# A feed-forward part with two buffers for its turned chunks, halves, activations and accumulators

## The chip, the cores and the metric

The kernel runs on one core of a Trainium2 chip. The metric is the device time of one execution in microseconds (us). The median of three timed runs of the kernel before is 804.09 us (803.25 to 804.28). TensorE is called PE in the profile, VectorE DVE, ScalarE ACT, GpSimd POOL and SyncE SP; PEld is PE's weight load.

## The reference, cut to what matters

The program is two transformer blocks over 16 sequences of 128 tokens with 128 features. The change lies in the first block's feed-forward part alone:

```python
x = x + _L0_xattn_ref(_layernorm(x, axis=-1), ctx_1024, ctx_1024, ...)
x = x + _L0_ffn_ref(_layernorm(x, axis=-1), ...)      # the part that is changed
x = x + _L1_xattn_ref(_layernorm(x, axis=-1), ctx_1024, ...)
x = x + _L1_ffn_ref(_layernorm(x, axis=-1), ...)
return x

def _L0_ffn_ref(x, ...):                # x: 16*128 tokens, 128 features
    residual = x
    h = (x - mu) * rsqrt(var + EPS) * ln_gamma + ln_beta
    y = silu(hf @ w1 + fc1_bias)        # w1: 128 x 512
    z = y @ w2 + fc2_bias               # w2: 512 x 128
    return residual + 0.5 * z.reshape(residual.shape)
```

What is added to x is 0.5 * z with the normalised input as the residual; x is normalised once outside and once inside the part, so each token has two scale factors (`rstd` and `rstd2`).

## The kernel before, in words

The program is a sequence of blocks, and every engine has its own instruction list in each. A block ends when all engines have reached its end: first attention, `feed_forward`, `second_attention`, `mixture`. Within a block the engines are held together by semaphores (`wait_ge`, and `at_least`, which is the same wait, left out where its value is zero or less).

`feed_forward` takes the 2048 tokens in four chunks of 512 (`CHUNKS` = 4, c = 0 to 3; `CH` = 4 tiles of 128 tokens each). The stages of one chunk, with the names that the prediction uses:

- LN(c), DVE, `layer_norms` (L1045, L1050): four operations write the once normalised rows to `n1`, four more the twice normalised ones to `n2`. `n2` has one buffer, so the second four wait until PE has turned the chunk before.
- T(c), PE, `transpose_in` (L979): four matmuls against the identity turn `n2` into PSUM `psH`.
- `scale_h`(c), ACT (L1019): gamma and beta, from `psH` to `h`.
- `split_h`(c), DVE (L1056, L1057): `h` is split in two halves, `hT[:, 0]` and `hT[:, 1]`.
- U(c), PE, `up` (L988 to L990): four groups of three matmuls of 512 columns into the four banks of `psY`.
- `silu`(c), ACT (L1027): four activations from `psY` to `y`.
- D(c), PE, `down` (L997): 32 matmuls of 128 columns into `psZ`.
- `residual`(c), DVE (L1062, L1065, L1068, L1070): four steps that end in the new `x` and its statistics.

The order is written out by hand for each engine. PE runs T0 U0 T1 U1 and then T2 D0 U2, T3 D1 U3, D2, D3. DVE puts between these stages the row statistics of the last four tiles (`late.moments`, `late.finish`, `turn_to_second`, `second_step`) and, before the last two residuals, those of the first eight tiles for the next block (`next_early.finish`). With one `psH`, T(c) waits for `scale_h`(c-1). With one `hT`, `split_h`(c) waits for U(c-1). With one `y`, `silu`(c) waits for D(c-1). With one `psZ`, D(c) waits for the first operation of `residual`(c-1). SP meanwhile issues loads of weights and the fills and key placements of the next block (`load_experts`, `blank_blocks`), which depend on nothing that PE, ACT or DVE do in this block. In the next block POOL waits for those fills (`pool.wait_ge(blank, 48)`, ahead of L1271), and places the queries (L1276) when DVE has written `s_q1T`.

Of the kernel before, what the change touches and what calls it, by code (L numbers as in the profile page):

```python
# [18 lines left out]
ALU = mybir.AluOpType  # L19
ACT = mybir.ActivationFunctionType  # L20
F32 = mybir.dt.float32
# [6 lines left out]
P = 128  # L28
# [6 lines left out]
def at_least(engine, semaphore, value):  # L35

    if not (isinstance(value, int) and value <= 0):
        engine.wait_ge(semaphore, value)
# [906 lines left out]
def feed_forward(nc, m):  # L945

    B, D = m.x.shape[1], m.x.shape[2]
    CH, N = 4, 4 * P
    CHUNKS = B // CH
    FT = m.w2f.shape[1]  # L950
    with ExitStack() as ctx:
        sb = lambda name, shape, dt=F32: ctx.enter_context(nc.sbuf_tensor(name, shape, dt))
        sem = lambda name: ctx.enter_context(nc.semaphore(name))
        n1 = sb("f_n1", [P, CHUNKS, CH, D])
        n2 = sb("f_n2", [P, CH, D])
        h = sb("f_h", [P, N])
        hT = sb("f_hT", [P, 2, N], F32R)
        y = sb("f_y", [P, FT, N])
        z = sb("f_z", [P, CH, D])
        b2h = sb("f_b2h", [P, D])  # L960
        psH = ctx.enter_context(nc.psum_tensor("psH", [P, N], F32))
        psY = ctx.enter_context(nc.psum_tensor("psY", [P, FT, N], F32))
        psZ = ctx.enter_context(nc.psum_tensor("psZ", [P, N], F32))
        n2_ready, h_full, h_copied, hT_ready = sem("f_n2_ready"), sem("f_h_full"), sem("f_h_copied"), sem("f_hT_ready")
        y_full, y_ready, z_full, z_read, chained = sem("f_y_full"), sem("f_y_ready"), sem("f_z_full"), sem("f_z_read"), sem("f_chained")
        with nc.Block() as block:
            @block.sync
            def _(sp):
                m.load_experts(sp)
                m.blank_blocks(sp)  # L970

            @block.tensor
            def _(pe):
                def transpose_in(c):

                    at_least(pe, h_copied, c)
                    pe.wait_ge(n2_ready, c + 1)
                    for t in range(CH):
                        last = pe.transpose(psH[:, t * P:(t + 1) * P], n2[:, t, :], m.ident[:])  # L979
                    last.then_inc(h_full, 1)  # L980

                def up(c):
                    pe.wait_ge(hT_ready, c + 1)
                    for f in range(FT):

                        at_least(pe, y_ready, (c - 1) * FT + f + 1)
                        lh, ll = m.w1f[:, 0, f * P:(f + 1) * P], m.w1f[:, 1, f * P:(f + 1) * P]
                        pe.matmul(psY[:, f, :], lh, hT[:, 0, :], start=True, stop=False)  # L988
                        pe.matmul(psY[:, f, :], lh, hT[:, 1, :], start=False, stop=False)
                        pe.matmul(psY[:, f, :], ll, hT[:, 0, :], start=False, stop=True).then_inc(y_full, 1)  # L990

                def down(c):
                    at_least(pe, z_read, c)
                    pe.wait_ge(y_ready, (c + 1) * FT)
                    for t in range(CH):
                        for f in range(FT):
                            last = pe.matmul(psZ[:, t * P:(t + 1) * P], y[:, f, t * P:(t + 1) * P], m.w2f[:, f, :],  # L997
                                             start=f == 0, stop=f == FT - 1)
                    last.then_inc(z_full, 1)


                transpose_in(0)
                up(0)
                transpose_in(1)
                up(1)
                for c in range(CHUNKS - 2):
                    transpose_in(c + 2)
                    down(c)
                    up(c + 2)
                down(CHUNKS - 2)  # L1010
                down(CHUNKS - 1)

            @block.scalar
            def _(act):
                def scale_h(c):
                    act.wait_ge(h_full, c + 1)

                    at_least(act, hT_ready, c)
                    act.activation(h[:], psH[:], ACT.Identity, scale=m.cols[:, m.gamma:m.gamma + 1],  # L1019
                                   bias=m.cols[:, m.beta:m.beta + 1]).then_inc(h_copied, 1)  # L1020

                def silu(c):
                    for f in range(FT):
                        act.wait_ge(y_full, c * FT + f + 1)

                        at_least(act, z_full, c)
                        act.activation(y[:, f, :], psY[:, f, :], ACT.Silu,  # L1027
                                       bias=m.cols[:, m.f1_bias + f:m.f1_bias + f + 1]).then_inc(y_ready, 1)

                scale_h(0)  # L1030
                scale_h(1)
                for c in range(CHUNKS - 2):
                    silu(c)
                    scale_h(c + 2)
                silu(CHUNKS - 2)
                silu(CHUNKS - 1)

            @block.vector
            def _(dve):
                chain = Chain(dve, chained)  # L1040

                def layer_norms(c):
                    for t in range(CH):
                        i = c * CH + t
                        chain.add(dve.tensor_scalar(n1[:, c, t, :], m.x[:, bass.ds(i, 1), :].rearrange("p a d -> p (a d)"),  # L1045
                                                    m.mean_var[:, bass.ds(i, 1), 0], m.rstd[:, bass.ds(i, 1)], ALU.subtract, ALU.mult))
                    chain.wait()
                    at_least(dve, h_full, c)
                    for t in range(CH):
                        last = dve.tensor_scalar(n2[:, t, :], n1[:, c, t, :], m.rstd2[:, bass.ds(c * CH + t, 1)], None, ALU.mult)  # L1050
                    last.then_inc(n2_ready, 1)

                def split_h(c):
                    dve.wait_ge(h_copied, c + 1)
                    at_least(dve, y_full, c * FT)
                    chain.add(dve.tensor_copy(hT[:, 0, :], h[:])).wait()  # L1056
                    dve.tensor_tensor(hT[:, 1, :], h[:], hT[:, 0, :].bitcast(F32), ALU.subtract).then_inc(hT_ready, 1)  # L1057

                def residual(c):
                    dve.wait_ge(z_full, c + 1)  # L1060
                    dst = m.x[:, bass.ds(c * CH, CH), :]
                    ins = dve.scalar_tensor_tensor(z[:, :, :], psZ[:].rearrange("p (t d) -> p t d", t=CH), 0.5, n1[:, c, :, :],  # L1062
                                                   ALU.mult, ALU.add)
                    ins.then_inc(z_read, 1)
                    chain.add(dve.tensor_tensor(dst, dst, b2h[:].rearrange("p (t d) -> p t d", t=1).to_broadcast([P, CH, D]), ALU.add))  # L1065
                    chain.wait()
                    dve.wait_ge(z_read, c + 1)
                    chain.add(dve.tensor_tensor(dst, dst, z[:, :, :], ALU.add)).wait()  # L1068
                    for t in range(CH):
                        last = dve.bn_stats(m.stats[:, bass.ds(c * CH + t, 1), :].rearrange("p a s -> p (a s)"),  # L1070
                                            m.x[:, bass.ds(c * CH + t, 1), :].rearrange("p a d -> p (a d)"))
                    chain.add(last)

                chain.add(dve.tensor_scalar(b2h[:], m.b2_bc[:], 0.5, None, ALU.mult))
                late, next_early = RowStatistics(dve, chain, m, EARLY, B), RowStatistics(dve, chain, m, 0, 2 * CH)
                layer_norms(0)
                split_h(0)
                layer_norms(1)
                late.moments(EARLY, B)
                late.finish()  # L1080
                split_h(1)
                layer_norms(2)
                late.turn_to_second()
                late.second_step()
                split_h(2)
                late.second_step()
                late.second_step()
                layer_norms(3)
                residual(0)
                split_h(3)  # L1090
                residual(1)

                chain.wait()
                next_early.finish()
                residual(2)
                residual(3)
                assert CHUNKS == 4
# [1109 lines left out]
```

## Time and profile before

| what | value |
|---|---|
| median of three runs | 804.09 us |
| profiled execution, its time | 808.04 us |
| its span | 806.3 us |
| mean granted TensorE clock | 0.91 of full speed |
| PE busy, share of the span | 665.3 us, 83% |
| DVE busy, share of the span | 489.3 us, 61% |
| ACT busy, share of the span | 348.9 us, 43% |
| feed-forward part, first to last DVE operation | 411.27 to 460.38 us |

The busy shares are means over four blocks that have different limits; the changed part is 49 us of the 806. Its own timeline is what matters, so the rows below are taken from that stretch. In a timeline row the first number is the start in us from the start of the span, the second the duration, and the bracket gives the engine's idle time before the row and what ended it. The PE clock of a stretch is a share of 2.4 GHz: 0.50 is 1.2 GHz.

### The profile page before, as it was taken

Reading aid. Unit: us, or ns where it says so; the run is one execution under the profiler, and the core shown is the slowest. Engines: PE = TensorE matmul, PEld = TensorE weight load, DVE = VectorE, ACT = ScalarE, POOL = GpSimd, SP = SyncE. Lnnn points to the kernel's source line nnn. Section 1 sums busy time; section 2 is a strip of 40 time slices with the busy share of each in tenths; the row PEclk is TensorE's granted clock in tenths of the full one; section 3 lists DMA queues with packets and bytes.
Section 4 is the critical chain, followed back from the end, with each engine's and each line's share of the span. In section 5 each row is a group of like instructions: output and inputs, shape, how many; then the busy total and the mean of one; then the engine's idle time right before and its main releaser. Section 6 shows DMA issues by size and latency. Waiting matters only on the chain. (4 is left out here: it accounts for less than half of the span.)

```text
span 806.3 us, 15810 instructions
## 1 busy us (share of the span) xinstructions
PE 665.3 (83%) x5534; PEld 554.1 (69%) x5534; DVE 489.3 (61%) x1333; ACT 348.9 (43%) x975; POOL 270.4 (34%) x280
## 2 busy tenths in 40 slices
PE   5697798989999999988568658999956893899985
PEld 5585677878777777876457535666636883788875
DVE  5677665666656666666857548877777531434343
ACT  2455455555656556564304135565531230444320
POOL 3055365332333333333200063534400473000473
PEclk8989898999999999999779859999975797799998
DMA  9200200000000000000056313434310002051144
GB/s 288 84 15 2 73 2 1 7 0 7 0 7 0 7 0 0 0 0 1 1 164 160 89 43 82 96 87 98 76 54 1 26 22 73 12 178 43 47 74 54
DMA packets 52588, 39.72 MB, mean 49 GB/s; under 512 B 4710, under 2 KB 46700, under 8 KB 52543
## 3 DMA queue, kind: packets, MB, share of 16 engines
q1 hardware_dynamic: 47278, 29.65, 13.2%
q0 software_dynamic: 4688, 8.24, 5.2%
q10 hardware_dynamic: 576, 1.25, 0.4%
q8 instruction: 26, 0.43, 0.2%
q14 instruction: 20, 0.16, 0.1%
HBM read 18.63 MB, written 5.77 MB: 30 GB/s over the span
## 5 line engine op out<-in xcount | busy, mean ns | idle before, releaser
L380 POOL TENSOR_TENSOR probs<-probs,rec 128x1024 f32<-128x1024 f32 x64 | 121.1, 1893 | 244.1 <-DVE rec L817 244.1
L465 ACT ACTIVATE probs<-psS,nmx 128x256 f32<-128x256 f32 x256 | 118.0, 473 | 121.0 <-DVE nmx L808 121.0
L808 DVE TENSOR_REDUCE nmx<-psS 128x4 f32<-128x1024 f32 x64 | 78.1, 1221 | 25.1 <-PE psS L600 24.7
L2163 DVE TENSOR_TENSOR m_a<-m_s,m_psU 128x256 f32<-128x256 f32 (+1 forms) x96 | 42.2, 443 | 67.6 <-ACT m_s L1976 67.5
L1976 ACT ACTIVATE m_s<-m_psG 128x256 f32<-128x256 f32 (+1 forms) x96 | 38.6, 402 | 94.8 <-PE m_psU L1888 94.8
L611 PE MATMUL psT<-ident,probs 128*128 128x128 f32 x512 | 72.2, 288 | 6.5 <-POOL probs L380 6.5
L600 PE MATMUL psS<-k,q 64*128 64x256 f32 x512 | 75.5, 416 | 0.0
L611 PEld LDWEIGHTS psT<-ident,probs 128*128 128x128 f32 x512 | 61.7, 149 | 8.4 <-POOL probs L380 8.3
L627 PE MATMUL psM<-probs,v 128*64 128x128 f32 x512 | 55.1, 294 | 9.5 <-ACT probs L475 9.5
L813 DVE COPY probs<-psT 128x512 f32<-128x512 f32 x64 | 44.1, 690 | 29.3 <-PE psT L611 29.3
L1880 POOL DMA_INDIRECT k1T<-expert_out,m_slot x32 | 31.0, 968 | 88.6 <-DMA expert_out<-m_eo 79.1
L475 ACT COPY probs<-psT 128x512 f32<-128x512 f32 x64 | 37.6, 587 | 49.0 <-PE psT L611 49.0
L600 PEld LDWEIGHTS psS<-k,q 64*128 64x128 f32 x512 | 46.0, 194 | 14.6 <-issue 7.0
L465 ACT ACTIVATION_READ_ACCUMULATOR probs<-psS,nmx 128x1 f32 x256 | 52.1, 203 | 0.0
L627 PE MATMUL psM<-probs,mv 128*64 128x128 f32 x512 | 51.8, 281 | 0.0
L627 PEld LDWEIGHTS psM<-probs,v 128*64 128x64 f32 x512 | 30.3, 141 | 30.4 <-issue 29.6
L1543 DVE TENSOR_REDUCE s_nmx<-s_psS 128x4 f32<-128x512 f32 x64 | 41.1, 685 | 14.1 <-PE s_psS L1333 14.1
L1482 ACT ACTIVATE s_pT<-s_psE 128x512 f32<-128x512 f32 x64 | 37.5, 598 | 25.1 <-PE s_psE L1356 24.7
L1874 POOL DMA_INDIRECT gathered<-m_u,m_slot x32 | 31.5, 984 | 45.2 <-DVE m_slot L2110 35.7
L1276 POOL DMA_DIRECT2D s_q_blocks<-s_q1T x64 | 37.4, 590 | 10.1 <-DVE s_q1T L1536 9.6
L1886 PE MATMUL m_psG<-m_uT,sgu 128*128 128x256 f32 x64 | 22.9, 358 | 16.2 <-DVE m_a L2163 16.2
L770 DVE TENSOR_SCALAR k<-psM,cols 128x256 f32<-128x256 f32 x64 | 27.9, 477 | 10.9 <-PE psM L536 10.9
(272 smaller groups left out, 1681.5 us busy)
## 6 DMA issues: line engine op xcount, KB each, us to landing
s_kc<-k1T SPq DMA_DIRECT2D x16, 256.0 KB
s_k_blocks<-k1T SPq DMA_DIRECT2D x64, 48.0 KB
s_q_blocks<-s_q1T POOLq DMA_DIRECT2D x64, 48.0 KB, 2.2
sgu_raw<-in_L_ffn_rg SPq DMA_DIRECT2D x8, 256.0 KB, 3.2
sgu_raw<-in_L_ffn_ru SPq DMA_DIRECT2D x8, 256.0 KB, 3.9
rd<-in_L_ffn_rd SPq DMA_DIRECT2D x8, 256.0 KB, 4.3
s_k_blocks<-zeros SPq DMA_DIRECT2D x1, 2048.0 KB, 13.8
s_q_blocks<-zeros SPq DMA_DIRECT2D x1, 2048.0 KB, 10.2
```

The source lines that it names most:

```text
L380: pool.tensor_tensor(part, part, rec[:, unit, :].rearrange("p (h k) -> p h k", k=1).to_broadcast([P, 4, 256]), ALU.mult).then_inc(probs_sc ...
L465: last = act.activation(pr[:, unit, r, i, :], psS[:, unit, r, 256 * i:256 * i + 256], ACT.Exp, bias=nmx[:, unit, h:h + 1], accum_out=total ...
L475: act.copy(pT[:, g % 2, 1, :, :], psT[:, 1, :].rearrange("p (t s) -> p t s", t=4)).then_inc(pT_ready[1], 1)
L600: last = pe.matmul(psS[:, unit, r, 256 * i:256 * i + 256], q[OWN[r], m, b * S:(b + 1) * S], k[OWN[r], m, keys, :], start=i == 0, stop=True ...
L611: last = pe.transpose(psT[:, r, c * P:(c + 1) * P], pr[:, unit, r, i, kt * P:(kt + 1) * P], ident[:])
L627: last = pe.matmul(psM[OWN[part], bank, i * S:(i + 1) * S], values, pT[:, unit, part, 2 * i + kt, :], start=kt == 0, stop=kt == 1)
L808: dve.tensor_reduce(nmx[:, unit, :], psS[:, unit, :, :].rearrange("p r (i k) -> p (r i) k", i=2), AX_X, ALU.max, negate=True).then_inc(max ...
L813: dve.tensor_copy(pT[:, unit, 0, :, :], psT[:, 0, :].rearrange("p (t s) -> p t s", t=4)).then_inc(pT_ready[0], 1)
L1482: act.activation(pT[:, j, :], psE[:, j % 2, :], ACT.Exp).then_inc(probs_ready, 1)
L1543: dve.tensor_reduce(nmx[:, b, j, :], psS[:, j % 2, :].rearrange("p (t k) -> p t k", t=G), AX_X, ALU.max, negate=True).then_inc(max_ready, 1)
L1976: act.activation(s[:, k % 2, 0:n], psG[:, k % 2, 0:n], ACT.Silu).then_inc(s_ready, 1)
L2163: dve.tensor_tensor(dst, s[:, k % 2, 0:n], psU[:, k % 2, 0:n], ALU.mult).then_inc(a_ready, 1)
```

## The change

`hT`, `y`, `psH` and `psZ` get a second buffer, chosen by `c % 2`, and the waits that guarded the single buffers look one chunk further back. `h`, `n2`, `z` and the four banks of `psY` stay as they are. T1 is issued before U0 and LN1 before `split_h`(0). On ACT `silu`(1) comes before `scale_h`(2), `silu`(2) before `scale_h`(3), and a silu of one column on data that is at hand is issued first. On DVE `split_h`(1) now comes before the statistics of the last four tiles, and `split_h`(3) before `residual`(0).

```diff
-        hT = sb("f_hT", [P, 2, N], F32R)
-        y = sb("f_y", [P, FT, N])
+        hT = sb("f_hT", [P, 2, 2, N], F32R)
+        y = sb("f_y", [P, 2, FT, N])
-        psH = ctx.enter_context(nc.psum_tensor("psH", [P, N], F32))
+        psH = ctx.enter_context(nc.psum_tensor("psH", [P, 2, N], F32))
-        psZ = ctx.enter_context(nc.psum_tensor("psZ", [P, N], F32))
+        psZ = ctx.enter_context(nc.psum_tensor("psZ", [P, 2, N], F32))
...
-                    at_least(pe, h_copied, c)
+                    at_least(pe, h_copied, c - 1)
...
-                    at_least(pe, z_read, c)
+                    at_least(pe, z_read, c - 1)
...
                 transpose_in(0)
+                transpose_in(1)
                 up(0)
-                transpose_in(1)
                 up(1)
+                transpose_in(2)
                 for c in range(CHUNKS - 2):
-                    transpose_in(c + 2)
                     down(c)
                     up(c + 2)
+                    if c == 0:
+                        transpose_in(3)
...
-                        at_least(act, z_full, c)
-                        act.activation(y[:, f, :], psY[:, f, :], ACT.Silu,
+                        at_least(act, z_full, c - 1)
+                        act.activation(y[:, c % 2, f, :], psY[:, f, :], ACT.Silu,
...
+                act.activation(y[:, 0, 0, 0:1], m.cols[:, 0:1], ACT.Silu)
                 scale_h(0)
                 scale_h(1)
-                for c in range(CHUNKS - 2):
+                silu(0)
+                for c in range(1, CHUNKS - 1):
                     silu(c)
-                    scale_h(c + 2)
-                silu(CHUNKS - 2)
+                    scale_h(c + 1)
                 silu(CHUNKS - 1)
...
-                    at_least(dve, y_full, c * FT)
-                    chain.add(dve.tensor_copy(hT[:, 0, :], h[:])).wait()
+                    at_least(dve, y_full, (c - 1) * FT)
+                    chain.add(dve.tensor_copy(hT[:, c % 2, 0, :], h[:])).wait()
...
                 layer_norms(0)
+                layer_norms(1)
                 split_h(0)
-                layer_norms(1)
+                split_h(1)
                 late.moments(EARLY, B)
                 late.finish()
-                split_h(1)
                 layer_norms(2)
...
                 layer_norms(3)
+                split_h(3)
                 residual(0)
-                split_h(3)
                 residual(1)
```

On PE at the start of the part (- before, + after) the four matmuls L979 are a T, and a group of L988, L989 and L990 is a quarter of a U:

```order
 L972 UNCONDITIONAL_BRANCH
-L979 MATMUL psH<-ident,f_n 128x128 x4
-L988 MATMUL psY<-f_hT,w1f 128x512
-L989 MATMUL psY<-f_hT,w1f 128x512
-L990 MATMUL psY<-f_hT,w1f 128x512
...
-L979 MATMUL psH<-ident,f_n 128x128 x4
+L979 MATMUL psH<-ident,f_n 128x128 x8
+L988 MATMUL psY<-f_hT,w1f 128x512
+L989 MATMUL psY<-f_hT,w1f 128x512
+L990 MATMUL psY<-f_hT,w1f 128x512
```

T1 stood behind the whole of U0 and now stands ahead of it. That is PE's only move.

On ACT over the whole part (L1019 becomes L1021, the scaling; L1027 becomes L1029, the silu; L1032 is the new silu of one column):

```order
-L1019 ACTIVATE f_h<-psH,cols 128x512 x2
-L1027 ACT_TABLE_LOAD
-L1027 ACTIVATE f_y<-psY,cols 128x512 x4
-L1019 ACTIVATE f_h<-psH,cols 128x512
-L1027 ACTIVATE f_y<-psY,cols 128x512 x4
...
+L1032 ACT_TABLE_LOAD
+L1032 ACTIVATE f_y<-cols 128x1
+L1021 ACTIVATE f_h<-psH,cols 128x512 x2
+L1029 ACTIVATE f_y<-psY,cols 128x512 x8
+L1021 ACTIVATE f_h<-psH,cols 128x512
+L1029 ACTIVATE f_y<-psY,cols 128x512 x4
```

The one table load moves ahead of both scalings, and two chunks of silu stand ahead of the third scaling.

On DVE at the start of the part, in the kernel before (LN0, `split_h`(0), LN1, then the statistics):

```order
L1045 TENSOR_SCALAR f_n<-x,mean_var,rstd 128x128 x4
L1050 TENSOR_SCALAR f_n<-f_n,rstd 128x128 x4
L1056 CAST f_hT<-f_h 128x512
L1057 TENSOR_TENSOR f_hT<-f_h,f_hT 128x512
L1045 TENSOR_SCALAR f_n<-x,mean_var,rstd 128x128 x4
L1050 TENSOR_SCALAR f_n<-f_n,rstd 128x128 x4
L104 BN_STATS stats<-x 128x6 x4
```

and in the changed one (L1048 and L1053 are the two halves of LN, L1059 and L1060 are `split_h`):

```order
L1048 TENSOR_SCALAR f_n<-x,mean_var,rstd 128x128 x4
L1053 TENSOR_SCALAR f_n<-f_n,rstd 128x128 x4
L1048 TENSOR_SCALAR f_n<-x,mean_var,rstd 128x128 x4
L1053 TENSOR_SCALAR f_n<-f_n,rstd 128x128 x4
L1059 CAST f_hT<-f_h 128x512
L1060 TENSOR_TENSOR f_hT<-f_h,f_hT 128x512
L1059 CAST f_hT<-f_h 128x512
L1060 TENSOR_TENSOR f_hT<-f_h,f_hT 128x512
L104 BN_STATS stats<-x 128x6 x4
```

LN1 moved ahead of the first split, and the second split ahead of the statistics.

## Rows read from the trace of the kernel before

**Rows 1.** Stretches, busy us and count of each engine, PE clock, DMA share, GB/s
```profile
416.20:421.90 5.70, 5.70 (x14) 4.43 (x15) 5.16 (x29) 0.00 (x0) 0.00 (x0) 0.50 1.06 298
421.90:425.30 3.40, 0.45 (x4) 0.23 (x3) 2.35 (x8) 2.88 (x4) 0.00 (x0) 0.98 1.20 291
425.30:429.70 4.40, 4.39 (x12) 3.44 (x13) 2.42 (x14) 1.60 (x3) 0.00 (x0) 0.61 0.30 76
429.70:449.30 19.60, 17.74 (x129) 16.17 (x127) 14.24 (x57) 6.41 (x10) 0.00 (x0) 1.00 0.77 199
452.00:457.40 5.40, 5.40 (x32) 5.23 (x32) 0.35 (x2) 0.00 (x0) 0.00 (x0) 0.68 0.00 0
```

**Rows 2.** Timeline of PE: start us, duration us, idle before and its releaser
```profile
416.20 0.80 PE L988 MATMUL psY<-f_hT,w1f 128*128 128x512 f32 x1 [2.06 <-DVE f_hT L1057]
...
421.49 0.86 PE L979 MATMUL psH<-ident,f_n 128*128 128x128 f32 x4
425.31 0.66 PE L988 MATMUL psY<-f_hT,w1f 128*128 128x512 f32 x1 [2.96 <-ACT f_y L1027]
...
430.17 3.74 PE L997 MATMUL psZ<-w2f,f_y 128*128 128x128 f32 x32
...
442.76 0.47 PE L988 MATMUL psY<-f_hT,w1f 128*128 128x512 f32 x1 [0.93 <-ACT f_y L1027]
...
445.58 3.73 PE L997 MATMUL psZ<-w2f,f_y 128*128 128x128 f32 x32
451.98 5.44 PE L997 MATMUL psZ<-w2f,f_y 128*128 128x128 f32 x32 [2.67 <-ACT f_y L1027]
```

**Rows 3.** Timeline of ACT
```profile
414.19 0.78 ACT L1019 ACTIVATE f_h<-psH,cols 128x512 f32<-128x512 f32 x1 [12.65 <-PE psH L979]
...
423.18 1.28 ACT L1027 ACT_TABLE_LOAD   x1
424.48 2.42 ACT L1027 ACTIVATE f_y<-psY,cols 128x512 f32<-128x512 f32 x4
...
441.93 2.42 ACT L1027 ACTIVATE f_y<-psY,cols 128x512 f32<-128x512 f32 x4 [2.85 <-PE psZ L997]
```

**Rows 4.** Timeline of DVE
```profile
411.42 1.11 DVE L1045 TENSOR_SCALAR f_n<-x,mean_var,rstd 128x128 f32<-128x128 f32 x4
412.56 0.87 DVE L1050 TENSOR_SCALAR f_n<-f_n,rstd 128x128 f32<-128x128 f32 x4
...
415.46 0.69 DVE L1057 TENSOR_TENSOR f_hT<-f_h,f_hT 128x512 fp32r<-128x512 f32 x1
...
418.00 0.87 DVE L104 BATCH_NORM_STATS2 stats<-x 128x6 f32<-128x128 f32 x4
...
422.12 0.16 DVE L85 TENSOR_TENSOR rstd<-rstd,root_tmp 128x4 f32<-128x4 f32 x1
...
426.26 0.36 DVE L122 TENSOR_TENSOR mean_var<-mean_var,rstd 128x4 f32<-128x4 f32 x2
...
444.82 0.64 DVE L109 BATCH_NORM_AGGREGATE mean_var<-stats 128x2 f32<-128x6 f32 x8
...
448.34 0.17 DVE L85 TENSOR_TENSOR rstd<-rstd,root_tmp 128x8 f32<-128x8 f32 x1
...
457.46 0.69 DVE L1062 SCALAR_TENSOR_TENSOR f_z<-psZ,f_n 128x512 f32<-128x512 f32 x1 [5.11 <-PE psZ L997]
...
459.51 0.87 DVE L1070 BATCH_NORM_STATS2 stats<-x 128x6 f32<-128x128 f32 x4
460.70 0.82 DVE L1522 TENSOR_SCALAR s_xs<-x,mean_var,rstd 128x128 f32<-128x128 f32 x2 [0.32 <-PEq L966]
```

**Rows 5.** Last fill for the next block: SP's timeline, its landing, then POOL's timeline
```profile
437.63 5.97 SPq L1169 DMA_DIRECT2D s_v_wide<-ones  x1
...
s_v_wide<-ones SPq DMA_DIRECT2D x1, 1024.0 KB, 14.0
...
471.00 4.74 POOL L1276 DMA_DIRECT2D s_q_blocks<-s_q1T  x8 [9.56 <-DVE s_q1T L1536]
```

More of the change, by code:

```diff
@@ L974, in transpose_in @@
                 def transpose_in(c):
-                    at_least(pe, h_copied, c)
+                    at_least(pe, h_copied, c - 1)
                     pe.wait_ge(n2_ready, c + 1)
                     for t in range(CH):
-                        last = pe.transpose(psH[:, t * P:(t + 1) * P], n2[:, t, :], m.ident[:])
+                        last = pe.transpose(psH[:, c % 2, t * P:(t + 1) * P], n2[:, t, :], m.ident[:])
                     last.then_inc(h_full, 1)
@@ L987, in up @@
                         lh, ll = m.w1f[:, 0, f * P:(f + 1) * P], m.w1f[:, 1, f * P:(f + 1) * P]
-                        pe.matmul(psY[:, f, :], lh, hT[:, 0, :], start=True, stop=False)
-                        pe.matmul(psY[:, f, :], lh, hT[:, 1, :], start=False, stop=False)
-                        pe.matmul(psY[:, f, :], ll, hT[:, 0, :], start=False, stop=True).then_inc(y_full, 1)
+                        pe.matmul(psY[:, f, :], lh, hT[:, c % 2, 0, :], start=True, stop=False)
+                        pe.matmul(psY[:, f, :], lh, hT[:, c % 2, 1, :], start=False, stop=False)
+                        pe.matmul(psY[:, f, :], ll, hT[:, c % 2, 0, :], start=False, stop=True).then_inc(y_full, 1)
                 def down(c):
-                    at_least(pe, z_read, c)
+                    at_least(pe, z_read, c - 1)
                     pe.wait_ge(y_ready, (c + 1) * FT)
@@ L996, in down @@
                         for f in range(FT):
-                            last = pe.matmul(psZ[:, t * P:(t + 1) * P], y[:, f, t * P:(t + 1) * P], m.w2f[:, f, :],
+                            last = pe.matmul(psZ[:, c % 2, t * P:(t + 1) * P], y[:, c % 2, f, t * P:(t + 1) * P], m.w2f[:, f, :],
                                              start=f == 0, stop=f == FT - 1)
@@ L1018, in scale_h @@
                     at_least(act, hT_ready, c)
-                    act.activation(h[:], psH[:], ACT.Identity, scale=m.cols[:, m.gamma:m.gamma + 1],
+                    act.activation(h[:], psH[:, c % 2, :], ACT.Identity, scale=m.cols[:, m.gamma:m.gamma + 1],
                                    bias=m.cols[:, m.beta:m.beta + 1]).then_inc(h_copied, 1)
@@ L1054, in split_h @@
                     dve.wait_ge(h_copied, c + 1)
-                    at_least(dve, y_full, c * FT)
-                    chain.add(dve.tensor_copy(hT[:, 0, :], h[:])).wait()
-                    dve.tensor_tensor(hT[:, 1, :], h[:], hT[:, 0, :].bitcast(F32), ALU.subtract).then_inc(hT_ready, 1)
+                    at_least(dve, y_full, (c - 1) * FT)
+                    chain.add(dve.tensor_copy(hT[:, c % 2, 0, :], h[:])).wait()
+                    dve.tensor_tensor(hT[:, c % 2, 1, :], h[:], hT[:, c % 2, 0, :].bitcast(F32), ALU.subtract).then_inc(hT_ready, 1)
                 def residual(c):
@@ L1061, in residual @@
                     dst = m.x[:, bass.ds(c * CH, CH), :]
-                    ins = dve.scalar_tensor_tensor(z[:, :, :], psZ[:].rearrange("p (t d) -> p t d", t=CH), 0.5, n1[:, c, :, :],
+                    ins = dve.scalar_tensor_tensor(z[:, :, :], psZ[:, c % 2, :].rearrange("p (t d) -> p t d", t=CH), 0.5, n1[:, c, :, :],
                                                    ALU.mult, ALU.add)
```

## The prediction, made before the changed kernel ran

> **What bounds the part now.** I read the timeline of PE through the feed-forward part first, because its matmuls are the largest work there, then ACT's and DVE's timelines at the places where PE is idle, then the granted clock of the same stretches, and last the transfers that the next block needs. The part runs from 411.3 us to the end of DVE's last statistics, 459.51 + 0.87 = 460.38 us; the next block's first DVE operation starts 0.32 us later [rows 4].
>
> PE's row has four holes behind its first U [rows 2]. 2.96 us before U1: T1 sat behind U0, so the second scaling, the table load and the first silu came only then [rows 3]. Twice 0.93 us, before U2 and U3, the same pattern a chunk apart: silu of the chunk before had to wait 2.85 us for D to finish with the single `y` [rows 3], and U needs the first of those silus. 2.67 us before D3, since silu of chunk 3 stood behind D2. Sum 2.96 + 0.93 + 0.93 + 2.67 = 7.5 us.
>
> The clock comes on top. U0 and T1 run at 0.50 of full speed (1.2 GHz). The clock rose as they ended, was spent on the hole (0.98 granted, PE busy 0.45 of 3.40 us) and fell again, so that most of U1 is slow (0.61). From 429.7 to 449.3 it is 1.00. D3, behind its own hole, is at 0.68 [rows 1]. What that costs: U1 takes from 425.31 to where T2 starts, and T2 is 0.43 us at full clock (half of the 0.86 of T1), so U1 is 430.17 - 0.43 - 425.31 = 4.4 us against 445.58 - 442.76 = 2.8 us at full clock, 1.6 us. D3 takes 5.4 instead of 3.7 us, 1.7 us [rows 2].
>
> **The change, part by part.** I build the new timeline from the old durations, in the profiled execution's own time.
>
> Start. LN is 1.11 + 0.87 us with 0.03 between them [rows 4]. LN1 follows LN0 directly: 413.43 to 415.45, its second half free to start once T0 is done, which it is when ACT starts scaling at 414.19 [rows 3]. The first split (cast 0.46 including its gap, then 0.69) started at 415.00 and ended at 416.15; it now waits for DVE and ends at 416.6. So U0 starts 0.45 to 0.5 us late, at 416.7. In exchange T1 runs at 415.5 to 416.2 in what was a hole of 2.06 us before U0, and its 0.86 us behind U0 vanish.
>
> ACT. Its idle time of 12.65 us ahead of the first scaling holds the start of the block at 411.2 [rows 3]. A load of 1.28 us and a silu of one column, which I put at 0.3 us (bounds 0 and the 0.69 us of a DVE operation of 512 columns; between them nothing changes), end at 412.8, with 1.4 us in hand. If that cover were gone it would cost at most what it took before. Row first: the load takes 1.28 us and silu starts 0.02 us behind it; the scaling ends at the load's start [rows 3]. *ScalarE: Activation LUTs*, section "What ACT_TABLE_LOAD costs", in the Trainium skill gives about 1.28 us for the load and about 1.38 us more for a drain, 2.66 us a switch. By the page the load would leave the start with nothing in hand; this trace shows no drain, and the measurement decides.
>
> Second chunk. `h` stays single, so the second scaling waits for the first split: 416.7 to 417.5, and the second split ends at 418.65. U0 at half clock lasts 421.49 - 416.20 = 5.3 us [rows 2], to 422.0. U1 needs the split (3 us early) and the first silu, which can follow the first group of U0 at 418.1. Silu needs 2.42 us for four, less than U0, so it ends 0.9 us behind U0. U1 follows U0 without a hole: 422.0 to 424.8 if the clock rises where it rose before.
>
> Third chunk. DVE's statistics took from 418.00 to 422.28 [rows 4], 4.28 us, now from 418.65 to 422.93. LN2 then ends at 424.95. T2 waits 0.2 us for it: 425.0 to 425.4. D0 takes 3.74 us, to 429.2. The third scaling stands behind the second silus (they end at 425.7) and is done at 426.5. DVE has `turn_to_second` and one step to do first: two operations in 0.36 us and seven of 0.20 us (`next_early.finish` below takes 3.69 us, of which the aggregates 0.68 with their gap, and the fifteen small operations behind them the rest, 0.20 each), together 1.8 us, to 426.8. The split ends at 427.9, 1.3 us before U2 wants it. U2: 429.2 to 432.0.
>
> Fourth chunk. Eight small steps (1.6 us) and LN3 (2.0 us) end at 431.6. T3 runs 432.0 to 432.4, D1 to 436.2. The fourth scaling stands behind the third silus (432.9) and ends at 433.7, the split at 434.9, 1.3 us before U3 at 436.2. U3 to 438.9, D2 to 442.7, D3 to 446.4. Silu of chunk 3 may start at 436.9, as its `y` was freed by D1.
>
> Check against the holes: 7.5 of waits, 1.6 and 1.7 of clock, 0.86 of T1, less 0.5 at the start and 0.2 at T2, is 11.0 us; D3 ended at 457.42 [rows 2] and now at 446.4.
>
> **What is late next: DVE.** A residual takes 460.38 - 457.46 = 2.92 us. `residual`(0) starts behind the fourth split at 434.9, `residual`(1) ends at 440.8. `next_early.finish` took 444.82 to 448.51, 3.69 us [rows 4], and ends at 444.5. `residual`(2) ends at 447.4 and `residual`(3) at 450.3, 0.9 us later than D3 alone would allow. The part ends at 450.3 instead of 460.4: 10.1 us less.
>
> Second `psZ`: D1 found the first accumulator read in time before, with no hole ahead of it. In the new order D3 would with one buffer wait for the first operation of `residual`(2), 444.5 + 0.7 = 445.2, where it wants 442.7: this buffer is worth 2.5 us. Against it stands a sentence of *TensorE: Matmul & The Clock Gate* in the Trainium skill (section on HAM oscillation): in the matmul kernel measured there, double buffering in PSUM gave no further gain. By that the buffer is worth 0, by the walk 2.5 us.
>
> After the part. The next block waits for its fills. The last is issued at 437.63, keeps SP's queue 5.97 us (to 443.6), and lands 14.0 us after issue, at 451.6 [rows 5]. SP's list is untouched and ends 6.7 us before 450.3. POOL, behind the wait for that fill, would be held to 451.6, 1 us into the next block. It first has something that others wait for when it issues the queries, at 471.00 [rows 5], which will be near 461. The key placements are issued ahead of this fill. So I put this at 0; if the whole block hung on the landing it would cost 1.3 us.
>
> **The rivals.**
> A. The walk above, 10.1 us of the profiled execution's 808.04. That execution is 3.95 us over the median and its span 1.74 us shorter than its time; nothing in the part explains the difference, so I take the same 10.1 us from the median: 794.0.
> B. The clock stays at half speed longer. For: U0 was slow throughout, and it had been at full speed during T0. If U1, T2 and D0 are slow too: U1 5.3 for 2.8, T2 0.86 for 0.43, D0 about 7.0 for 3.74 (an estimate, by U's ratio 5.3/2.8), 6.2 us more, less the 0.2 of T2's wait; DVE's 0.9 us of lateness hides in it. Net 10.1 - 5.1 = 5.0 us: 799.1. Against: the clock rose before as U0 ended, and after 3.5 us of U1.
> C. D3, not DVE, sets the end, or a clock that rises in U0: 0.9 us more at most, 793.1.
> D. The next block takes the gain back, because something with a fixed time (the fills) holds it. Held to 451.6 and started afresh, 1.3 us less: 795.3. For no change at all the fills would have to land 9 us later than they did.
> E. Slower: PE never gets its clock in the part. Counted from U0, four U at 5.3, four D at 7.0 and T2 and T3 at 0.86 are 50.9 us; PE ends at 416.7 + 50.9 = 467.6 and a residual at 470.5, 10.1 us later than before: 814.2. It turns slower from about 20 us more of half clock (10.1 us of gain, half a microsecond lost in each). Against: with the holes gone PE is busier, not idler, and 19.6 us in a row ran at 1.00 with smaller holes in them [rows 1].
> F. The change doesn't do what it says. ACT's order has one table load, ahead of the scalings, so that part holds. A wait that I overlooked between two chunks would give back 1 to 4 us: 795 to 798.
>
> **How the numbers follow.** A with C 0.80, B and F 0.12, D 0.03, E 0.03, no change for a reason unknown 0.02. The predicted time is A's, 794.0. The later blocks see their clock at other moments, which I allow 1.5 us on either side. The range reaches from C less that, 791.6, to F's worse end, 798.2; B lies outside it. Within 0.2% (1.6 us, about what a measurement of this kernel can tell from no change): 0.03. Faster 0.94, slower 0.03.
>
> **What would show it.** PE without holes over 0.3 us from U0 to the end of D3; D3 at full clock, 3.7 us, ending near 446.4; no table load between the second scaling and the first silu; a hole on DVE before the fourth split of about 2 us, none before `residual`(2) and `residual`(3); POOL's first copy in the next block at 451.6; the queries issued near 461; the blocks before and after as long as they were, within 1.5 us. A hole in front of U1 or D0, or D3 above 4 us, would prove it wrong, and so would a next block that is longer by what this one gained.

## The result: faster by 0.9%, with a smaller gain than forecast

| | before | changed | ratio, 95% interval |
|---|---|---|---|
| median of 19 runs each | 806.07 us (801.67 to 811.45) | 799.09 us (795.04 to 801.57) | 0.991 (0.9887 to 0.9932) |
| span of the profiled execution | 806.3 us | 793.3 us | |
| feed-forward part in it | 49.1 us | 38.6 us | |

The forecast was 794.0 us, 10.1 below a median of 804.09 of three runs. The 19 runs of before have a median of 806.07, and the changed kernel is 7.0 us below that, so the measured 799.09 lies 5.1 us above the forecast and 0.9 us outside the range (791.6 to 798.2). Of the 5.1 us, 2.0 are the base (804.09 against 806.07) and 3.1 the gain (10.1 against 7.0). In the profiled executions the part became 10.5 us shorter, close to the walk's 10.1. So the mechanism in the part held in the main, and two terms around it did not: the base, and the share of the gain that survives to the end of the program.

PE in the part of the changed kernel (timeline: start us, duration us, idle before and its releaser), to be read against [rows 2]:

```profile
410.67 1.12 PE L979 MATMUL psH<-ident,f_n 128*128 128x128 f32 x4 [1.05 <-DVE f_n L1053]
411.73 0.80 PE L988 MATMUL psY<-f_hT,w1f 128*128 128x512 f32 x1
...
420.20 0.63 PE L979 MATMUL psH<-ident,f_n 128*128 128x128 f32 x4 [1.08 <-DVE f_n L1053]
420.66 3.74 PE L997 MATMUL psZ<-w2f,f_y 128*128 128x128 f32 x32
...
427.43 3.74 PE L997 MATMUL psZ<-w2f,f_y 128*128 128x128 f32 x32
430.92 0.48 PE L988 MATMUL psY<-f_hT,w1f 128*128 128x512 f32 x1
...
433.77 7.30 PE L997 MATMUL psZ<-w2f,f_y 128*128 128x128 f32 x64
```

T1 is ahead of U0. The holes of 2.96, 0.93, 0.93 and 2.67 us are gone; D2 and D3 are one row of 7.30 us. One hole is left, 1.08 us before T2, which waits for DVE's LN2. The stretches of the same trace show the clock (busy us and count of PE, PEld, DVE, ACT, POOL, then the granted clock, DMA share and GB/s), against [rows 1]:

```profile
411.70:415.30 3.60, 3.60 (x9) 2.82 (x9) 2.53 (x12) 2.07 (x3) 0.00 (x0) 0.50 1.01 299
415.30:441.10 25.80, 24.70 (x177) 22.48 (x175) 21.70 (x91) 11.12 (x17) 0.00 (x0) 1.00 0.77 192
```

It rose inside U0 and stayed up to the end of D3. In a_again, a second profile of the same kernel, U0 was faster still (3.8 us from its first row to U1's, here 4.5), T2 then waited 1.74 us for LN2 instead of 1.08, and the part is as long as here. So what the clock gives in U0 and U1 is lost again in the wait for DVE. ACT's timeline, against [rows 3]:

```profile
406.25 1.28 ACT L1032 ACT_TABLE_LOAD   x1 [6.95 <-PEq L930]
407.54 0.20 ACT L1032 ACTIVATE f_y<-cols 128x1 f32<-128x1 f32 x1
409.66 0.78 ACT L1021 ACTIVATE f_h<-psH,cols 128x512 f32<-128x512 f32 x1 [1.91 <-PE psH L979]
411.82 0.78 ACT L1021 ACTIVATE f_h<-psH,cols 128x512 f32<-128x512 f32 x1 [1.39 <-PE psH L979]
413.42 0.69 ACT L1029 ACTIVATE f_y<-psY,cols 128x512 f32<-128x512 f32 x1 [0.81 <-PE psY L990]
```

The load and the silu of one column end 1.9 us before the first scaling; the first silu follows the first group of U0. DVE's end of the part, against [rows 4]:

```profile
428.58 0.43 DVE L1059 CAST f_hT<-f_h 128x512 fp32r<-128x512 f32 x1 [2.13 <-ACT f_h L1021]
...
435.42 0.64 DVE L109 BATCH_NORM_AGGREGATE mean_var<-stats 128x2 f32<-128x6 f32 x8
...
441.98 0.67 DVE L1065 SCALAR_TENSOR_TENSOR f_z<-psZ,f_n 128x512 f32<-128x512 f32 x1
...
444.01 0.87 DVE L1073 BATCH_NORM_STATS2 stats<-x 128x6 f32<-128x128 f32 x4
445.21 0.60 DVE L1525 TENSOR_SCALAR s_xs<-x,mean_var,rstd 128x128 f32<-128x128 f32 x2 [0.32 <-PEq L966]
```

Behind the fourth split DVE has no idle time. D3 ended at 441.07 and the last residual began only at 441.98, so DVE sets the end, 0.9 us late, as the walk had it. The fills of the next block, against [rows 5] (SP's timeline, then POOL's):

```profile
432.11 5.98 SPq L1172 DMA_DIRECT2D s_v_wide<-ones  x1
```
```profile
455.18 4.75 POOL L1279 DMA_DIRECT2D s_q_blocks<-s_q1T  x8 [9.21 <-DVE s_q1T L1539]
```

The last fill landed 12.7 us after its issue, at 444.8, before POOL asked for it: POOL's first copy came 0.2 us into the block (445.42), where the prediction had it held for 1 us. Its queries went out 10.0 us into the block, against 10.3 before. The fills cost nothing.

### The profile page after: what moved, and what is told of

Same layout as the page of the kernel before. It is cut to its first block and busy times, and to the rows that moved or that the text cites. A ratio compares the mean times of both kernels' runs of the same rounds, so it can differ in the third digit from the quotient of the medians.

```text
span 793.3 us, 15804 instructions
## 1 busy us (share of the span) xinstructions
PE 657.9 (83%) x5534; PEld 548.0 (69%) x5534; DVE 488.5 (62%) x1333; ACT 350.4 (44%) x976; POOL 270.7 (34%) x280
## 5 line engine op out<-in xcount | busy, mean ns | idle before, releaser
L1979 ACT ACTIVATE m_s<-m_psG 128x256 f32<-128x256 f32 (+1 forms) x96 | 38.6, 402 | 95.2 <-PE m_psU L1891 95.2
L534 PE MATMUL psM<-xt,wq 128*128 128x256 f32 x64 | 21.2, 331 | 16.5 <-DVE attended L824 14.9
```

What stands on the lines that cost most here:

```text
L1979: act.activation(s[:, k % 2, 0:n], psG[:, k % 2, 0:n], ACT.Silu).then_inc(s_ready, 1)
```

## The experiments

Four lengths are read from every profile: the first attention, from the span's start to the first DVE operation of the part; the part, to the end of its last statistics; the second attention, to the start of its last `s_at` operation on DVE; and the rest. A ratio is the time over that of runs of before beside it on the same chip, with its 95% interval.

| kernel | span | first attention | part | second attention | rest |
|---|---|---|---|---|---|
| before | 806.3 | 411.3 | 49.1 | 133.5 | 212.4 |
| before, again (b_again) | 802.4 | 408.8 | 46.9 | 133.8 | 212.9 |
| before, third (b_third) | 806.4 | 411.0 | 49.1 | 133.5 | 212.8 |
| before, fourth (b_fourth) | 804.0 | 406.1 | 49.1 | 133.6 | 215.2 |
| changed | 793.3 | 406.3 | 38.6 | 134.8 | 213.6 |
| changed, again (a_again) | 794.5 | 410.0 | 38.4 | 134.8 | 211.3 |
| changed, third (a_third) | 797.9 | 410.8 | 38.4 | 134.9 | 213.8 |
| late table load (a_late_table) | 795.1 | 410.7 | 38.4 | 135.0 | 211.0 |
| one psZ (a_one_z) | 803.1 | 412.2 | 43.6 | 133.1 | 214.3 |
| buffers alone (b_buffers) | 799.2 | 408.7 | 41.8 | 133.1 | 215.6 |
| bias on POOL (a_bias_pool) | 795.4 | 410.2 | 39.5 | 133.0 | 212.6 |
| the same, LN2 earlier (a_best) | 789.0 | 406.5 | 38.5 | 133.0 | 211.0 |
| clock held in before (b_warm) | 805.9 | 410.6 | 47.5 | 135.0 | 212.8 |
| filled hole (a_fill) | 795.9 | 410.5 | 38.4 | 133.6 | 213.5 |
| filled hole again (a_fill_again) | 792.3 | 409.1 | 38.6 | 133.1 | 211.5 |
| bias in DVE's holes (a_holes) | 789.2 | 406.5 | 36.7 | 134.7 | 211.4 |
| again (a_holes_again) | 794.5 | 410.2 | 36.6 | 133.1 | 214.6 |
| both (a_holes_fill) | 792.3 | 409.3 | 36.8 | 132.6 | 213.6 |

### Both kernels again: where does the missing gain go?

Before, unchanged:

> The kernel before, once more, for a second profile of its blocks. Theory 1 (the feed-forward part gains its 10 us in every execution, and what is missing in the medians is the granted clock of the other blocks, which differs from execution to execution): the part is again 48 to 50 us long, while the first attention and the blocks behind differ by 1 to 5 us from the first profile. Theory 2 (the 49.1 us of the first profile were a bad case, and the usual part is shorter, so that less is to be gained): the part is 46 to 47.5 us here. Theory 3 (the blocks behind really become longer by the change): the stretch from the end of the part to the end of the span is 345 to 347 us here as in the first profile, and 348 to 350 in the changed one.

The changed kernel, unchanged:

> The changed kernel once more. Theory 1: the part again 38 to 39.5 us, the stretch behind it anywhere from 344 to 350 us, the ratio to before 0.988 to 0.993. Theory 2: the part 39 to 41 us. Theory 3: the stretch behind it again 348 to 350 us.

Before, a third and a fourth profile:

> The kernel before, a third profile. Is the part 46.9 us long (U1 at full clock) or 49.1 us (U1 mostly at half), and is the second attention again 133.5 to 133.8 us?

> The kernel before, a fourth profile, for the same two questions. If the part is 46.9 us in both, the first profile was the rarer case, and the gain of the part is nearer to 8.5 than to 10.5 us.

The changed kernel, a third profile:

> The changed kernel again, on one chip with the next. If the fall of the clock in the second attention follows from the change, it is there again, with 134.8 us for that block; if it is chance, 133.0 to 133.8 us are as likely.

The third and fourth profile of before took 808.15 and 805.74 us, in one run each. Measured: b_again 803.88 us (12 runs, ratio 0.998, 0.9951 to 1.0009), a_again 795.68 us (6 runs, 0.9876, 0.9832 to 0.992), a_third 796.55 us (6 runs, 0.9904, 0.9872 to 0.9935). The part of before is 49.1 us in three profiles and 46.9 in one, mean 48.6; the changed part is 38.4 to 38.6 in all. In the one short case the clock rose inside U0 and U1 ran at full clock, behind the same hole of 2.96 us; D3 took 5.4 us in all four. So theory 2 falls: the first profile was the usual case, and the part gains 10.1 us in the mean. Theory 1 holds for the first attention, which the change doesn't touch and which differs by 6 us among executions (406.1 to 412.2 in the table). That is scatter, with like ranges for both kernels (406.1 to 411.3 and 406.3 to 410.8), and explains no missing gain in a mean of many runs. Theory 3 as it was put falls: the whole stretch behind the part is 345.9 to 348.8 us long in the four profiles of before and 346.1 to 348.7 in the three of the changed kernel. It holds for a piece of it: the second attention is 133.5 to 133.8 us in the four profiles of before and 134.8 to 135.0 in the three of the changed kernel and in that with the late table load.

### The second attention: a fall of the clock

```diff
+                        if isinstance(c.pair, int) and c.pair == 1 and w == 0:
+                            for _ in range(24):
+                                pe.matmul(psN[:, 384:512], m.ident_b[:, 0:3 * H], m.ident_b[:], start=True, stop=True)
                         if half == 0 and ahead:
                             next_scores(2)
```

> The changed kernel with 24 small matmuls whose results nobody reads, on PE in a hole of 1.7 us in the second pair of the second attention, 35 us behind the part. In all three profiles of kernels with the short part the clock fell to half for 3.4 us around that hole, in both of before and in that with one psZ it did not, and the second attention was 134.8 to 135.0 us long against 133.1 to 133.8. Theory (the 1.2 us that the second attention became longer are this fall): no fall, and 133.2 to 133.8 us. Rival (something else of the shift, the fills or the keys): 134.8 us as before.

> The changed kernel with the 24 small matmuls in the second attention. If the fall is there in most timed runs, this is 1.0 to 1.3 us faster than the changed kernel beside it; if it is seldom there, the two are within 0.5 us.

Both kernels have the same hole of 1.70 us on PE some 35 us into the block. PE's timeline in the changed kernel, then in before:

```profile
481.62 1.10 PE L1336 MATMUL s_psS<-s_k_blocks,s_q1T 128*128 128x512 f32 x2 [1.70 <-DVE s_nmx L1546]
```
```profile
497.42 1.10 PE L1333 MATMUL s_psS<-s_k_blocks,s_q1T 128*128 128x512 f32 x2 [1.70 <-DVE s_nmx L1543]
```

The stretch of 4 us that begins 36 us into the block, in the changed kernel, in before, and (the same work, 35.6 us in) in a_fill_again, whose 44 matmuls include some of the small ones:

```profile
481.20:485.20 4.00, 3.48 (x29) 2.42 (x30) 3.64 (x10) 1.15 (x3) 0.30 (x1) 0.80 0.04 10
```
```profile
496.70:500.70 4.00, 3.19 (x34) 2.27 (x34) 3.86 (x10) 1.35 (x4) 0.29 (x1) 1.00 0.07 16
```
```profile
483.60:487.60 4.00, 3.66 (x44) 2.57 (x40) 3.86 (x10) 1.35 (x4) 0.29 (x1) 1.00 0.07 14
```

In the changed kernel the clock falls behind the hole (0.80 here) and PE gets fewer matmuls done (29 against 34). With the 24 small matmuls in the hole it stays at 1.00, and the block is 133.6 and 133.1 us long. The stretch from 37 to 40 us into the block shows the two states apart, in a_again and then in a_best, which has no small matmuls:

```profile
485.70:488.70 3.00, 3.00 (x22) 1.77 (x22) 2.90 (x8) 0.58 (x1) 0.29 (x1) 0.50 0.02 5
```
```profile
482.36:485.36 3.00, 3.00 (x37) 2.26 (x36) 2.48 (x9) 1.76 (x4) 0.29 (x1) 1.00 0.02 5
```

The 18 profiles divide without exception: the six with some 3.4 us at 0.50 behind this hole have a second attention of 134.7 to 135.0 us, the twelve without it 132.6 to 133.8. So the 1.2 us is that fall. That the small matmuls prevent it is less certain: it is absent in all three profiles that have them, but also in nine of the fifteen that don't. In time, a_fill has 797.89 (0.9888, 0.9854 to 0.9922) and a_fill_again 793.96 (0.9866, 0.984 to 0.9891). The latter ran beside a_third, with 796.55: 2.6 us less, where the expectation had 1.0 to 1.3. The mean of the 11 runs with the fill is 2.1 us below that of the 31 of the changed kernel, with an uncertainty of about 1.7 (2.0 us when each time is taken over the mean of before on its own chip): the direction is that of the theory, the size not measured well. The fall doesn't always come when the part is short: a_bias_pool, a_best and a_holes_again have 133.0 to 133.1 us without the fill, a_holes has 134.7, and b_warm, whose part is long, has 135.0. So it is not the change itself that brings it; that it depends on the moment at which the hole comes is the reading left, and was not tried by itself.

### The table load back behind the second scaling

```diff
-                act.activation(y[:, 0, 0, 0:1], m.cols[:, 0:1], ACT.Silu)
```

> The changed kernel without the silu of one column, so that the table load comes back between the second scaling and the first silu. In the trace of the changed kernel the scaling ends at 412.60 and the first silu starts at 413.42; a load of 1.28 us in between makes it start at 413.9, 0.5 us late, and the silus then catch up within U0, whose groups come every 1.3 us where it is slow. Expected: 0.0 to 0.2 us on the part, the same time. Rival (the early load carries part of the gain): 0.5 to 1.3 us longer.

Measured: part 38.36 us against 38.37 in a_again, 797.16 us (0.9888, 0.9851 to 0.9924). The early load carries nothing of the gain. ACT's timeline:

```profile
416.84 1.28 ACT L1029 ACT_TABLE_LOAD   x1
418.14 5.24 ACT L1029 ACTIVATE f_y<-psY,cols 128x512 f32<-128x512 f32 x8
```

The eight silus of two chunks run without a hole behind the load: U0's first groups were waiting for them, and nothing waited for the silus. With U0 to hide the silus, the 1.28 us were free in both places that were tried.

### One psZ

```diff
-        psZ = ctx.enter_context(nc.psum_tensor("psZ", [P, 2, N], F32))
+        psZ = ctx.enter_context(nc.psum_tensor("psZ", [P, 1, N], F32))
...
-                    at_least(pe, z_read, c - 1)
+                    at_least(pe, z_read, c)
```

> The changed kernel with one psZ. Walk through the changed trace: D1, which starts at 427.43, has to wait for the first operation of the first residual, which DVE reaches behind the fourth split at 430.3: 2.9 us; D3 waits for that of the third residual near 441.2, and the last residual ends near 447.8 instead of 444.9: 2.9 us longer. The prediction's walk had 2.5 us, at D3. Rival (double buffering in PSUM gains nothing, as the sentence in the Trainium skill's TensorE: Matmul & The Clock Gate has it for its kernel): 0.

Measured: part 43.59 us, 5.1 more than the 38.5 of the others; 801.63 us (0.9939, 0.9911 to 0.9967). PE's timeline and two stretches:

```profile
436.02 5.46 PE L997 MATMUL psZ<-w2f,f_y 128*128 128x128 f32 x32 [2.80 <-DVE f_z L1065]
...
448.95 3.84 PE L997 MATMUL psZ<-w2f,f_y 128*128 128x128 f32 x32 [1.15 <-DVE f_z L1065]
```
```profile
433.20:436.00 2.80, 0.02 (x1) 0.00 (x0) 1.75 (x4) 0.98 (x2) 0.00 (x0) 1.00 0.55 143
436.00:441.20 5.20, 5.18 (x31) 5.18 (x32) 2.13 (x6) 0.00 (x0) 0.00 (x0) 0.67 0.59 146
```

The wait of D1 is 2.80 us where the expectation had 2.9. What it left out is the clock: it was 1.00 in the hole and fell as D1 began, so D1's row is 5.46 us instead of 3.74 (0.67 granted), and PE lost 1.7 us more. The sentence of *TensorE: Matmul & The Clock Gate* in the Trainium skill (section on HAM oscillation) that PSUM double buffering gained nothing belongs to its kernel; here the second accumulator is worth 5.1 us, because DVE reads it behind other work. About 1.7 of them are the clock's, in the one profile that there is.

### The buffers alone

The second buffers and their waits, with the orders of PE, ACT and DVE and the place of the table load as before:

```diff
                 transpose_in(0)
-                transpose_in(1)
                 up(0)
+                transpose_in(1)
                 up(1)
...
-                silu(0)
-                for c in range(1, CHUNKS - 1):
+                for c in range(CHUNKS - 2):
                     silu(c)
-                    scale_h(c + 1)
+                    scale_h(c + 2)
...
-                layer_norms(1)
                 split_h(0)
-                split_h(1)
+                layer_norms(1)
...
+                residual(0)
                 split_h(3)
-                residual(0)
```

> The second buffers alone, in the old orders on PE, ACT and DVE and with the table load where it was. By a walk through the trace of before: up to U1 nothing changes (the 2.96 us hole stays), U2 and U3 follow D0 and D1 at once (twice 0.93 us), D3 follows D2 (2.67 us, and the 1.7 us of slow clock behind that hole), DVE follows 3 us behind D3: the part is 5.5 to 6.5 us shorter than before, 41 to 43.5 us. Rival (the buffers do nothing without the new order): 47 to 49 us. Rival (the buffers are all): 38.5 us.

Measured: part 41.82 us, 800.08 us (0.9925, 0.9894 to 0.9955). PE's timeline:

```profile
422.34 0.76 PE L988 MATMUL psY<-f_hT,w1f 128*128 128x512 f32 x1 [2.96 <-ACT f_y L1027]
...
427.09 3.74 PE L997 MATMUL psZ<-w2f,f_y 128*128 128x128 f32 x32
430.58 0.48 PE L988 MATMUL psY<-f_hT,w1f 128*128 128x512 f32 x1
...
440.21 7.30 PE L997 MATMUL psZ<-w2f,f_y 128*128 128x128 f32 x64
```

As walked, the first hole stays and the other three go. Of the 10.1 us that the part gains, the buffers bring 6.7 (48.6 to 41.8) and the new orders with the early table load the other 3.4. This profile has the slow U1, though; against the three of before that have it too (49.1) the buffers bring 7.3.

### The clock held in the kernel before

```diff
                 transpose_in(1)
+                idle(12)
                 up(1)
...
                 down(CHUNKS - 2)
+                idle(20)
                 down(CHUNKS - 1)
```

`idle(n)` issues n matmuls of 128 columns into a PSUM bank that nobody reads.

> The kernel before with 12 matmuls whose results nobody reads in the hole before U1 and 20 in the hole before D3, into a PSUM bank that is not used. It keeps all waits and takes the clock's part away. If half of the second profile's D3 at half clock costs what the prediction had, D3 is 3.7 instead of 5.4 us long and the part 45.2 to 45.6 us, against 46.9 and 49.1. Then the changed kernel's 38.4 us owe 6.8 us to the waits and 1.7 to 3.9 to the clock. Rival (the matmuls cost what they save): 46.9 or more.

Measured: part 47.45 us, 805.13 us (0.9983, 0.9951 to 1.0015). PE's timeline:

```profile
421.53 2.84 PE L1005 MATMUL psIdle<-w2f,ident 128*128 128x128 f32 x24
...
446.92 4.63 PE L1005 MATMUL psIdle<-w2f,ident 128*128 128x128 f32 x40
451.39 3.74 PE L998 MATMUL psZ<-w2f,f_y 128*128 128x128 f32 x32
```

The rival is right on the time, for a reason of size: each of these matmuls is two instructions (x24 for 12, x40 for 20), so the second group ran 4.6 us in a hole of 2.67. D2 began at 443.36, so D3 followed 8.03 us behind D2's start, against 451.98 - 445.58 = 6.40 in before [rows 2]: 1.6 us late. D3 did take 3.74 instead of 5.44 us. Without the overrun the part would be about 45.8 us. That is an estimate from this one profile; by it the waits of the change are worth some 7 us (45.8 to 38.4) and the clock some 3 (48.6 to 45.8). No run shows the two apart without the overrun.

### Bias additions off DVE

`a_bias_pool` moves the addition of the bias to x, which needs nothing of the matmuls, from each residual to POOL, and `a_best` also puts LN2 ahead of the statistics.

```diff
+            @block.gpsimd
+            def _(pool):
+                for c in range(CHUNKS):
+                    pool.wait_ge(n2_ready, c + 1)
+                    dst = m.x[:, bass.ds(c * CH, CH), :]
+                    pool.tensor_tensor(dst, dst, b2h[:].rearrange("p (t d) -> p t d", t=1).to_broadcast([P, CH, D]), ALU.add).then_inc(offset, 1)
```

> The changed kernel with the addition of the bias to x (0.72 us in each residual on DVE) moved to POOL, which is idle in this part. If DVE sets the end of the part, as the prediction has it, four times 0.72 less put its last residual behind D3: D3 ends 3.8 us before the end of the part in the changed trace, a residual is then 2.2 us, so 1.6 us are gained: 36.9 us. If PE sets it, 0.7 us are gained (the one addition behind D3). If POOL's additions hold DVE up while both run, 0 or less.

> The same, and LN2 ahead of the statistics of the last four tiles on DVE. T2 then follows U1 at once (1.08 us hole gone), T3 waits 0.5 us for LN3 instead: 0.4 to 0.8 us more, 36.2 us for the part. With the clock as in the other executions the time is 1.5 to 2.5 us below the changed kernel's.

Measured: parts of 39.52 and 38.50 us against 38.4; 797.79 us (0.9885, 0.9851 to 0.9919) and 796.95 us (0.9886, 0.9848 to 0.9923). The third case of a_bias_pool's expectation came, and a_best missed its 36.2 us by 2.3. POOL's timeline of a_bias_pool and then DVE's:

```profile
412.48 1.30 POOL L978 TENSOR_TENSOR x<-x,f_b2h 128x512 f32<-128x512 f32 x1 [15.00 <-DVE f_n L1061]
415.36 1.38 POOL L978 TENSOR_TENSOR x<-x,f_b2h 128x512 f32<-128x512 f32 x1 [1.58 <-DVE f_n L1061]
```
```profile
412.31 2.06 DVE L1056 TENSOR_SCALAR f_n<-x,mean_var,rstd 128x128 f32<-128x128 f32 x4
...
415.65 1.64 DVE L1068 TENSOR_TENSOR f_hT<-f_h,f_hT 128x512 fp32r<-128x512 f32 x1
```

The four normalisations take 2.06 instead of 1.11 us and the split 1.64 instead of 0.69 while POOL adds: 0.95 us each, on the path to U0 and U1. Both are the same in a_best. POOL's third addition (425.67) met two small operations on DVE that took 1.46 us, against 0.36 for such a pair in before [rows 4]; the fourth met DVE mostly idle.

So the same additions were put on DVE itself where it waits anyway:

```diff
                 split_h(0)
+                offset(0)
                 split_h(1)
+                layer_norms(2)
                 late.moments(EARLY, B)
                 late.finish()
-                layer_norms(2)
...
                 layer_norms(3)
+                offset(1)
+                offset(2)
                 split_h(3)
+                offset(3)
```

(`offset(c)` is the addition that left `residual(c)`.)

> The changed kernel with the four additions of the bias to x taken out of the residuals and put on DVE itself where it waits (one ahead of the second split, two ahead of the fourth, one behind it), and LN2 ahead of the statistics of the last four tiles. POOL does nothing, so the 0.95 us that each of its additions kept DVE is not paid. If DVE set the end of the part, it is now PE: D3 ends 0.5 to 1.1 us earlier as T2 no longer waits, and a residual of 2.2 us follows: 36.2 to 36.9 us for the part, against 38.4. Rival (LN2 moved ahead delays the third split and U2): 37.5 us or more.

> The kernel with the bias additions in DVE's holes again. Its part was 36.7 us against 38.4, so 1.7 us less than the changed kernel beside it, if nothing else differs; its first timing was 6 us less, which the part can't explain, and I expect 1 to 3 us.

> The same with the 24 small matmuls: 133.2 to 133.8 us for the second attention, against 134.7 in the one profile without them, and 0 to 1.3 us less time.

Measured: a_holes 792.04 us (0.9837, 0.9792 to 0.9883), a_holes_again 795.12 us (0.9876, 0.9851 to 0.99), a_holes_fill 793.94 us (0.9869, 0.9845 to 0.9893). The parts are 36.6 to 36.8 us, as expected. DVE's timeline of a_holes:

```profile
426.44 1.41 DVE L1064 TENSOR_TENSOR x<-x,f_b2h 128x512 f32<-128x512 f32 x2
428.20 0.43 DVE L1059 CAST f_hT<-f_h 128x512 fp32r<-128x512 f32 x1 [0.35 <-ACT f_h L1021]
...
440.82 0.69 DVE L1069 SCALAR_TENSOR_TENSOR f_z<-psZ,f_n 128x512 f32<-128x512 f32 x1 [0.21 <-PE psZ L997]
```

The hole of 2.13 us ahead of the fourth split holds two additions, and the last residual now waits for PE: the bound has changed hands. Beside a_third on one chip a_holes_again is 1.4 us faster by its median, about the 1.7 us of the part. The 6 us of the first comparison are more than the part can give; that the rest is scatter of the blocks that it doesn't touch is argued (its profile has one of the shortest first attentions, 406.5 us), not shown. The version is faster than both kernels: the mean of its 12 runs is 793.9 us, against 798.2 for the changed kernel and 805.8 for before. Taken over before on each chip it is 3.8 us below the changed kernel, of which its part explains 1.7. With the small matmuls on top (a_holes_fill) it is the same, 793.9.

## Why the prediction came out as it did

By its own steps:

- **The four holes, T1 out of the way, U0 half a microsecond late**: right for those four. Before T2 a hole of 1.08 us is left where the walk had 0.2, so the sign "PE without holes over 0.3 us" did not come. The part began 4.98 us earlier in this span, and moved by that the walk has U0 at 411.7, the end of D3 at 441.4 and that of the part at 445.3; measured 411.73, 441.07 and 444.88.
- **The clock in the part**: it rose inside U0 instead of at its end, so that U1 ended 0.7 us earlier than walked; the wait for LN2 grew from 0.2 to 1.08 us and took that back. The two misses cancel because DVE, not PE, gives T2 its start.
- **The table load**: hidden, as stated; and it would have been hidden where it stood too.
- **DVE late next, by 0.9 us**: right, and a_holes shows that taking 0.72 us out of each residual moves the bound to PE.
- **Second psZ, "worth 2.5 us"**: the term was mis-sized. The walk saw D3's wait and missed D1's, since `residual`(0) now stands behind the fourth split (by the walk's own times it reads `psZ` at 434.9 to 435.6, where D1 wants to start at 432.4, 3.2 us), and it left out the clock's fall in that wait. Measured 5.1 us.
- **The next block and its fills at 0**: right for the fills. Not for the block: about 1.2 us came back there as a fall of the clock, of which rival D had only the size. The sign "the blocks before and after as long as they were, within 1.5 us" was no test of the change: the first attention came out 5.0 us shorter, and differs as much between profiles of before.
- **"I take the same 10.1 us from the median: 794.0"**: this step failed. The part gained what the walk had (48.6 to 38.4 in the means of the profiles), but the median was one of three runs of a kernel whose 96 runs in this study range over 11 us around a mean of 805.8; 804.09 was 1.7 us below that. The mean of the changed kernel's 31 runs is 798.2, so the whole difference is 7.7 us, with an uncertainty of about 1.1, not 10.1. Of the 2.4 us between, about 1.2 is the fall in the second attention, if the timed runs have it as all three profiles do; the other 1.2 are of the size of the uncertainty, and no run pins them on a block. The range allowed 1.5 us for the clock of the other blocks and nothing for the base.
- **Rival B's 799.1**: it equals the measured median by chance. Its mechanism, U1, T2 and D0 at half speed and a part only 5 us shorter, did not come: they ran at 1.00, and the part is 10.1 us shorter.

## What to carry to other kernels

Walk the timeline engine by engine with measured durations when buffers are doubled: it gave the new length of a 49 us part as 39.0 us, against 38.4 to 38.6 measured, though two of its steps missed and cancelled. But carry the gain to the whole program with the scatter of the whole program: three runs do not fix a base whose runs spread over 11 us, and the blocks behind a part that moved need not keep their length (1.2 us here). Doubling buffers pays only as far as the order of the engine that frees them allows, so look at what stands ahead of the operation that frees each one.

## What the runs showed of the hardware

- Holes of nearly the same length do not always cost the same. PE's 1.70 us hole in the second attention was followed by a fall to half clock in some executions and not in others (134.7 to 135.0 against 132.6 to 133.8 us for the block); the clock stayed up in all three profiles with small matmuls in it, and in nine of the fifteen without. The hole of 2.96 us before U1 was followed by a slow U1 (4.4 us) in three profiles of before and by a fast one (2.8 us) in the fourth. The 2.80 us hole before D1 in a_one_z cost another 1.7 us by the clock.
- While an addition of 128x512 ran on POOL (1.3 us), the DVE operations beside it took 0.95 us longer, twice in a row and in both kernels that had it, and 1.1 us the third time in a_bias_pool. The statistics of DVE beside the third addition of a_best took 0.87 us, as without it. An idle engine was not a free one.
- Mean granted clock and span go together over the 19 timed runs of the changed kernel: 0.921 with 793.3 us, 0.910 with 799.8 us. That these 6 us are the clock's is argued from the two going together, not shown.
